# The output projection with its result turned, and the reciprocal row sums spread by two rounded products

## The edit

The row sums: DVE takes the reciprocals of a part in one instruction, copies them rounded to fp32r and subtracts, so that a high and a low part exist; GpSimd multiplies the identity with both in one instruction with broadcast operands (and one more for the front tile); TensorE multiplies a rounded matrix of ones with the high and the low diagonals, over 240 or 368 columns, instead of a plain fp32 product. The projection: w_o stands as the stationary operand and o is moved, so the result has the 256 outputs on the partitions (two blocks) and the 212 tokens along the columns; it is summed in that form. The sum of attention b is turned back by four transposes and added to xn in the middle of the loop; that of attention a is turned back in the experts' loop. The offsets of the start are changed as well.

```diff
@@ -209,6 +209,11 @@
         eng.wait_ge(self.loaded[i % self.ring], 16 * (i // self.ring + 1))
 
 
+def turned_s(G):
+
+    return G["s"][:].rearrange("p u d -> p (u d)")[:, 0:KT * NS].rearrange("p (k n) -> p k n", k=KT)
+
+
 def layer0_attentions(nc, G, a, M):
 
 
@@ -234,19 +239,20 @@
     NPR = 3
     NPB = 4
     LAG = 2
-    PRODUCT = {**{0: -12, 1: -11, 2: -10, 3: -9, 4: -8, 5: -7}, "is": "PRODUCT"}
+    PRODUCT = {**{0: -12, 1: -11, 2: -10, 3: -9, 4: -8, 5: -6}, "is": "PRODUCT"}
     COPY = {**{0: -11, 1: -10, 2: -9, 3: -8, 4: -7, 5: -5}, "is": "COPY"}
     STAT = {**{0: -10, 1: -7, 2: -6, 3: -5}, "is": "STAT"}
-    NORM = {**{0: -8, 1: -5, 2: -4, 3: -3}, "is": "NORM"}
+    NORM = {**{0: -9, 1: -5, 2: -4, 3: -3}, "is": "NORM"}
     ROPE = {**{0: -8, 1: -4, 2: -3, 3: -2}, "is": "ROPE"}
     TURN = {**{0: -6, 1: -3, 2: -2, 3: 0}, "is": "TURN"}
     SPLIT = {**{0: -5, 1: -2, 2: -1, 3: 1}, "is": "SPLIT"}
-    AT_START = {"PRODUCT": (-12, -11, -10, -9, -8, -7), "COPY": (-11, -9, -8, -7, -6, -6), "STAT": (-9, -7, -6, -5), "NORM": (-6, -6, -5, -4), "ROPE": (-6, -4, -2, -2), "TURN": (-6, -4, -2, -2), "SPLIT": (-2, -2, -1, 2)}
+    AT_START = {"PRODUCT": (-12, -11, -10, -10, -8, -7), "COPY": (-11, -9, -8, -7, -7, -6), "STAT": (-9, -7, -6, -5), "NORM": (-6, -6, -6, -4), "ROPE": (-7, -5, -5, -4), "TURN": (-5, -5, -4, -3), "SPLIT": (-2, -2, -1, 1)}
     V_SPLIT, V_LOW, W_SPLIT = -1, -1, (-15, -13)
-    WEIGHTS_AT_START = ((None, -9), (-10, -6))
+    WEIGHTS_AT_START = ((None, -8), (-10, -6))
     O_MUL, O_ADD = 11, 12
-    MASK_FIRST = (4, 6)
-    KEY_GAINS, QUERY_GAINS = (1, 6), 10
+    X2_TURN = TILES * (HKV - 1) + O_MUL + 2
+    MASK_FIRST = (1, 4, 6)
+    KEY_GAINS, QUERY_GAINS = (0, 6), 10
     LAST_PRODUCT = {0: 1, 1: 3, 2: 4, 3: 5}
     ROWS_STAT, ROWS_NORM, ROWS_TURN, ROWS_ROUTE, ROWS_TOP, ROWS_POWER, ROWS_SHARES = 51, 52, 54, 57, 58, 58, 60
     ROUTES = KT * NS
@@ -321,6 +327,8 @@
         fills += [("heads", 4 * i + r, 0) for i, r in at(TURN, s)]
         if group_at(O_MUL, s) is not None:
             fills.append(("out", group_at(O_MUL, s), 0))
+        if s == X2_TURN:
+            fills.append(("x2", 0, 0))
     fill = {f: i for i, f in enumerate(fills)}
     batch_no = {f: sum(x[0] == "batch" for x in fills[:i]) for i, f in enumerate(fills) if f[0] == "batch"}
 
@@ -340,8 +348,10 @@
         PW = FROWS + NT * PCOLS
         pth, ptl = S.sb("pth", [P, 2, PW], F32R), S.sb("ptl", [P, 2, PW], F32R)
         nm, rs, rr = S.sb("nm", [P, 2 * NPR]), S.sb("rs", [P, S_]), S.sb("rr", [P, S_])
-        diag, rsum = S.sb("diag", [P, COLS]), S.sb("rsum", [P, COLS])
+        diag, rsum = S.sb("diag", [P, 2, COLS], F32R), S.sb("rsum", [P, COLS])
+        rparts, ones = S.sb("rparts", [P, S_, 2], F32R), S.sb("ones", [P, P], F32R)
         o, woraw = S.sb("o", [P, REP, NS]), S.sb("woraw", [P, REP, HID])
+        x2t = S.sb("x2t", [P, KT, NS])
         NX = NT + len(SLOTS)
         st, mv = S.sb("st", [P, NX, 6]), S.sb("mv", [P, NX, 2])
         rin, rstd, lnw = S.sb("rin", [P, NX]), S.sb("rstd", [P, NX]), S.sb("lnw", [P, KT])
...
@@ -611,10 +623,12 @@
                 f = fill["sums", q, 0]
                 wait_fill_used(pe, f - NPB)
                 pe.wait_ge(diag_s, q + 1)
-                if with_front(q):
-                    pe.matmul(psP[f % NPB][:, 0:FROWS], G["ones"][0:FROWS, :], diag[0:FROWS, 0:FROWS], start=True, stop=True)
-                pe.matmul(psP[f % NPB][:, FROWS:COLS], G["ones"][0:ROWS, :], diag[0:ROWS, FROWS:COLS], start=True,
-                          stop=True).then_inc(filled, 1)
+                if q == 0:
+                    pe.wait_ge(cleared, 2)
+                lo = 0 if with_front(q) else FROWS
+                for part in range(2):
+                    mm = pe.matmul(psP[f % NPB][:, lo:COLS], ones[:], diag[:, part, lo:COLS], start=part == 0, stop=part == 1)
+                mm.then_inc(filled, 1)
 
             def project(i):
 
@@ -622,10 +636,20 @@
                 pe.wait_ge(o_out, NPART * (i + 1))
                 pe.wait_ge(wo_in, 16 * (i + 1))
                 wait_fill_used(pe, f - NPB)
+                for k in range(KT):
+                    for h in range(REP):
+                        mm = pe.matmul(psP[f % NPB][:, k * NS:(k + 1) * NS], woraw[:, h, k * P:(k + 1) * P], o[:, h, :],
+                                       start=h == 0, stop=h == REP - 1)
+                mm.then_inc(filled, 1)
+
+            def turn_x2():
+
+                f = fill["x2", 0, 0]
+                pe.wait_ge(added, HKV)
+                wait_fill_used(pe, f - NPB)
                 for t, (c, n) in enumerate(SLOTS):
-                    for h in range(REP):
-                        mm = pe.matmul(psP[f % NPB][0:n, t * HID:(t + 1) * HID], o[:, h, c:c + n], woraw[:, h, :],
-                                       start=h == 0, stop=h == REP - 1)
+                    for k in range(KT):
+                        mm = pe.transpose(psP[f % NPB][0:n, t * HID + k * P:t * HID + (k + 1) * P], x2t[:, k, c:c + n], G["ident"][:])
                 mm.then_inc(filled, 1)
 
             def turn_rows(t):
@@ -677,6 +701,8 @@
                     route_rows()
                 if group_at(O_MUL, s) is not None:
                     project(group_at(O_MUL, s))
+                if s == X2_TURN:
+                    turn_x2()
 
         @block.scalar
         def _(act):
...
@@ -942,10 +970,12 @@
             def reciprocals(q):
                 s = last_of[q]
                 dve.wait_ge(probs, s + 1)
-                if with_front(q):
-                    f = s - PT
-                    dve.reciprocal(rr[0:FROWS, f:f + 1], rs[0:FROWS, f:f + 1])
-                dve.reciprocal(rr[0:ROWS, s - PT + 1:s + 1], rs[0:ROWS, s - PT + 1:s + 1]).then_inc(recip, 1)
+                t = slice(s - PT if with_front(q) else s - PT + 1, s + 1)
+                dve.reciprocal(rr[:, t], rs[:, t])
+                dve.drain()
+                dve.tensor_copy(rparts[:, t, 0], rr[:, t])
+                dve.drain()
+                dve.tensor_tensor(rparts[:, t, 1], rr[:, t], rparts[:, t, 0].bitcast(F32), ALU.subtract).then_inc(recip, 1)
 
             def scaled(q):
 
@@ -966,21 +996,27 @@
                 wait_filled(dve, ("out", i, 0))
                 if i:
                     dve.wait_ge(added, i)
+                y = psP[fill["out", i, 0] % NPB][:, 0:KT * NS].rearrange("p (k n) -> p k n", k=KT)
+                dst = x2t[:] if i < HKV else turned_s(G)
+                if i % HKV == 0:
+                    if i:
+                        dve.wait_ge(q_tabs, 1 + 3 * len(SLOTS))
+                    dve.tensor_copy(dst, y).then_inc(added, 1)
                 else:
-                    dve.wait_ge(k_tabs, 6)
-                    dve.wait_ge(q_tabs, 1 + 3 * len(SLOTS))
+                    dve.tensor_tensor(dst, y, dst, ALU.add).then_inc(added, 1)
+
+            def add_x2():
+                wait_filled(dve, ("x2", 0, 0))
+                dve.wait_ge(k_tabs, 6)
+                dve.wait_ge(q_tabs, 1 + 3 * len(SLOTS))
                 for t, (_, n) in enumerate(SLOTS):
-                    y = psP[fill["out", i, 0] % NPB][0:n, t * HID:(t + 1) * HID]
-                    dst = G["x2" if i < HKV else "s"][0:n, t, :]
-                    if i == HKV:
-                        x = dve.tensor_copy(dst, y)
-                    else:
-                        x = dve.tensor_tensor(dst, y, G["xn"][0:n, t, :] if i == 0 else dst, ALU.add)
-                x.then_inc(added, 1)
+                    y = psP[fill["x2", 0, 0] % NPB][0:n, t * HID:(t + 1) * HID]
+                    x = dve.tensor_tensor(G["x2"][0:n, t, :], y, G["xn"][0:n, t, :], ALU.add)
+                x.then_inc(x2_out, 1)
 
             def rows_statistics():
 
-                dve.wait_ge(added, HKV)
+                dve.wait_ge(x2_out, 1)
                 for t, (_, n) in enumerate(SLOTS):
                     dve.bn_stats(M["st"][0:n, t, :], G["x2"][0:n, t, :])
                 dve.drain()
@@ -1014,10 +1050,12 @@
             dve.memset(M["mv"][:], 0.0)
             dve.memset(R["val"][:], 0.0)
             dve.memset(G["mhalf"][:], -0.5)
-            dve.memset(G["ones"][:], 1.0)
+            dve.memset(rs[:], 1.0).then_inc(cleared, 1)
             dve.memset(G["logits"][:], 0.0)
             dve.memset(mv[:], 0.0)
+            dve.memset(G["ones"][:], 1.0)
             dve.drain()
+            dve.tensor_copy(ones[:], G["ones"][:]).then_inc(cleared, 1)
             dve.wait_ge(x_in[0], 16)
             x_statistics(0)
             for t in x_batches[0]:
@@ -1033,6 +1071,8 @@
                     heads_low(i, r)
                 if group_at(O_ADD, s) is not None:
                     add_out(group_at(O_ADD, s))
+                if s == X2_TURN + 1:
+                    add_x2()
                 for i, r in at(NORM, s):
                     if i >= HKV:
                         mean(i, r)
@@ -1127,16 +1167,18 @@
             def diagonal(q):
 
                 s = last_of[q]
```

(46 more changed lines are left out.)

## What the kernel has to compute

```python
x = L0_attn_x                      # 1 x 1024 x 256
xn = _layernorm(x, axis=-1)
s = attention_a(xn)                # 16 heads, 4 key/value heads, D = 128, causal, softmax
g = silu(ffn_b(xn))                # attention_b, + residual, rmsnorm, router, 8 experts, top 2
x = x + s * g
# inside ffn_b:
attn = softmax(scores, axis=-1)
o = einsum('bhqk,bkhd->bqhd', attn, v).reshape(B, S, H * HD)
x = o @ wo + residual              # residual is xn
# then layer 1: xn = layernorm(x); windowed attention * silu(experts with adapters); x = x + s * g
```

## Baseline

| what | value |
|---|---|
| measured times, three runs | 566.76, 570.02, 634.49 us; median 570.02 us |
| the profiled execution | 566.7 us, its slowest core's span 564.9 us |
| TensorE (PE) busy | 513.0 us, 91% |
| DVE busy | 375.8 us, 67% |
| ScalarE (ACT) busy | 308.6 us, 55% |
| GpSimd (POOL) busy | 251.5 us, 45% |
| spans of the eight cores | 559.1 to 564.9 us |

### One profiled run, no edit

The page is one execution under the profiler, slowest core; times in us unless marked ns, Lnnn a source line. Parts: engine busy times, 40 slices in busy tenths (PEclk is TensorE's granted clock), DMA queues, the critical chain, the costliest instruction groups (busy, mean ns, idle before and its releaser), DMA issues. The chain is left out here.

```text
span 564.9 us, 10109 instructions; the slowest of 8 cores (559.1 to 564.9 us)
## 1 busy us (share of the span) xinstructions
PE 513.0 (91%) x3326; PEld 455.8 (81%) x3326; DVE 375.8 (67%) x1036; ACT 308.6 (55%) x779; POOL 251.5 (45%) x317
## 2 busy tenths in 40 slices
PE   1766899999999999999989897999999999879996
PEld 1755788989888888898877786999999997557774
DVE  5666788577577786877866744555897664656552
ACT  2456577476487685894865541446543432124562
POOL 1127369263385585775654202632332232214550
PEclk9999899999999999999989999999999999989999
DMA  5593100110300201101007010799777760000000
GB/s 162 121 168 91 38 1 1 38 58 1 94 2 2 93 2 47 49 2 37 1 2 247 14 38 1 203 239 299 253 253 251 257 184 2 0 1 2 1 2 15
DMA packets 24615, 46.19 MB, mean 82 GB/s; under 512 B 3701, under 2 KB 17405, under 8 KB 24565
## 3 DMA queue, kind: packets, MB, share of 16 engines
q1 hardware_dynamic: 24565, 45.56, 27.6%
HBM read 45.34 MB, written 0.22 MB: 81 GB/s over the span
## 5 line engine op out<-in xcount | busy, mean ns | idle before, releaser
L1772 PE MATMUL e_psU<-m_xt,m_w_raw 128*128 128x212 f32 x448 | 88.8, 342 | 1.9 <-PEq L100 1.9
L1772 PEld LDWEIGHTS e_psU<-m_xt,m_w_raw 128*128 128x128 f32 x448 | 77.5, 189 | 2.4 <-issue 2.3
L767 ACT ACTIVATE l_pth<-l_psP 128x480 fp32r<-128x480 f32 (+2 forms) x104 | 50.6, 536 | 44.4 <-PE l_psP L592 44.0
L1936 POOL TENSOR_TENSOR m_gl<-e_gf,e_gh 128x212 fp32r<-128x212 f32 x56 | 36.4, 652 | 80.6 <-ACT e_gh L1837 80.6
L759 ACT ACTIVATE l_pr<-l_pr,l_nm 120x964 f32<-120x964 f32 (+4 forms) x56 | 56.0, 1001 | 21.6 <-DVE l_nm L933 21.5
L939 DVE TENSOR_TENSOR l_ptl<-l_psP,l_pth 128x480 fp32r<-128x480 f32 (+2 forms) x104 | 59.8, 612 | 4.8 <-ACT l_pth L767 4.6
L933 DVE CUSTOM_DVE_ANT_0 l_pr<-l_psS,g_mask 120x964 f32<-120x964 f32 (+3 forms) x48 | 55.1, 1149 | 10.9 <-PE l_psS L67 10.6
L65 PE MATMUL l_psO<-l_pth,l_vh 128*128 128x240 f32 (+1 forms) x192 | 57.2, 298 | 0.8 <-DVE l_ptl L939 0.8
L65 PE MATMUL l_psJ<-m_wh,m_xh 128*128 128x256 f32 (+2 forms) x148 | 50.3, 340 | 6.0 <-ACT l_vraw L727 3.8
L67 PE MATMUL l_psO<-l_pth,l_vl 128*128 128x240 f32 (+1 forms) x192 | 54.0, 281 | 0.0
L66 PE MATMUL l_psO<-l_ptl,l_vh 128*128 128x240 f32 (+1 forms) x192 | 53.8, 280 | 0.0
(11 more groups left out here) (258 smaller groups left out, 1378.7 us busy)
## 6 DMA issues: line engine op xcount, KB each, us to landing
m_w_raw<-in_w_experts SPq DMA_DIRECT2D x28, 768.0 KB, 5.2
c_w_raw<-in_w_experts SPq DMA_DIRECT2D x8, 384.0 KB, 5.5
c_raw<-in_w_qkv_c SPq DMA_DIRECT2D x8, 328.0 KB, 5.1
m_wraw<-in_w_qkv_b SPq DMA_DIRECT2D x4, 512.0 KB, 4.2
l_woraw<-in_w_o_b SPq DMA_DIRECT2D x4, 512.0 KB, 4.4
m_wraw<-in_w_qkv_a SPq DMA_DIRECT2D x4, 512.0 KB, 5.3
l_woraw<-in_w_o_a SPq DMA_DIRECT2D x4, 512.0 KB, 3.6
c_lr<-in_lora SPq DMA_DIRECT2D x6, 224.0 KB, 9.2
```

What stands on the lines that cost most here:

```text
L767: act.activation(split_probs(pth, s, b), bank_of(s, b), ACT.Copy).then_inc(pt_hi, 1)
L1772: mm = pe.matmul(psU[n % NU][:, j * NS:(j + 1) * NS], W.raw[:, i % W.ring, c:c + P], xt[:, k, :], start=k == 0, stop=k == KT - 1)
L1936: pool.tensor_tensor(gl[:, n % G4, :], gf[:, n % G4, :], gh[:, n % G4, :].bitcast(F32), ALU.subtract).then_inc(g_lo, 1)
```

## Forecast, written ahead of the run

TensorE was taken to bound the first attention stage. Savings of 5.6, 3 and 2 us less about 1 us gave 9.6 us net, perhaps a fifth lost to waits, plus 1 to 3 us from the start: 559 us, range 552 to 566.

## Measured

The edit cost 0.6% of the run time.

The changed kernel takes 571.14 us (median of 20 runs) against 567.26 us for the kernel before (20 runs): ratio 1.006, interval 1.0036 to 1.0084. It is slower by 3.9 us by these medians and by 3.4 us by the ratio, where 559 us was forecast.

A forecast was written before the change was run, and what follows sets the result against it.

The forecast's parts named there:

- every TensorE time that is removed should shorten the kernel nearly one for one: First attention stage: TensorE, busy 39.18 of 40 us, sets the time, so its savings there shorten the kernel about equally.
- a fifth of the gain for new waits: Allowance on the forecast gain: a fifth of it may be lost in new short waits.
- DVE gets about 10 us of small operations in all: First attention stage: two small operations and two drains per part, 0.4 us each time, fit in DVE's idle time.
- The terms of TensorE's saving: Attention stage: projections save 5.6 us, row-sum products 3 us, front-tile parts 2 us; turnings back cost 1 us; net 9.6.
- The reordered start: Between 30 and 60 us: works on some 10 us of idle TensorE, mostly waits for copies and row maxima; gains 1 to 3.
- GpSimd was called even: Row-sum diagonals: one 480-element instruction replaces two of 0.58 us; since 512 elements take 1.29 us, no gain or loss.
- The way to the other side: Drains delay DVE's row maxima 0.5 us in each of 24 parts, the start's order adds waits; gain eaten, 572 us.

## Review

### Why the prediction was wrong

The main cause: the rounded products need the reciprocals as a high and a low part, and the change has DVE make these, with a drain ahead of each, 24 times in the stretch of DVE work between row maxima. The next scores wait for that string, and not for TensorE's own work alone. From a reciprocal to DVE's next work it takes 0.62 us instead of 0.07. Making the two parts on GpSimd instead, with all else of the change kept, brought 562.3 and 563.4 us (the kernel before: 567.2), and the attentions ended at 343.6 us instead of 349.9 (347.7 before). Adding the two operations to the kernel before, into a tile that nothing reads, cost 15.7 us of attention time by itself (582.7 us).

- TensorE is busy in 39.18 of 40 us, so every TensorE time that is removed should shorten the kernel nearly one for one. This is the step that failed. TensorE was full, and DVE's string beside it was as long: behind a projection that ended at 260.01 us DVE worked through copy, scaling, rope, reciprocal and maximum to 264.04, and TensorE through its own work to 264.19, which is the 0.15 us that also lie between a maximum and the next scores where TensorE does wait. Two chains of the same length look in the table of busy times like one engine at 98% and another at 79%. DVE's idle time in that stretch lies at other places, where it waits itself, 2.13 us of it just before that string begins, for the projection. After the change TensorE was busy 37.82 us of 40 and waited 20.0 us for row maxima in all, 11.2 before. In the middle four of the eight groups TensorE's work fell by 4.1 us and they took 2.4 us more. The prediction allowed a fifth of the gain for new waits. Even with the parts made on GpSimd, only 1.2 of 4.0 us of saved work shortened them, and the turned projection with the new offsets alone shortened them by 1.4 us.
- DVE gets about 10 us of small operations in all, which its idle time can hold. The size was near: 0.55 us each time instead of 0.4, and 12.6 us for 24. That it could be held was wrong. A group has seven tiles, counted from 0, and the reciprocals come in tiles 1, 3 and 5. In tile 1 the time could be held: with the offset that makes the maximum of tile 1 first, the new row sums cost 6.0 us of attention time, without that offset 11.7 us. In tiles 3 to 5 it could not: moving the reciprocals behind the maximum there left the group at 38.9 us, as the maximum of the next tile was late instead.
- The terms of TensorE's saving: two rounded products of 240 columns take 0.22 us instead of 0.41, as forecast. A turned projection takes 2.72 us, not 2.56, so it saves 0.54 us a group and not 0.70. By the page TensorE's busy time fell by 6.9 us (513.0 to 506.1), where 9.6 us was forecast.
- The turned projection with the new offsets, the row sums left as before, ended the attentions 2.8 us earlier (ratio 0.9971, interval 0.9923 to 1.0018), and the row sums alone 11.7 us later. So the change is a small gain and a larger loss, of which the offset for tile 1 takes back 5.8 us.
- The reordered start was to bring 1 to 3 us. It is not seen: row maximum 17 (of 56, counted from 0) came 1.4 us earlier on core 2 (133.49 against 134.92 us), but on the mean of the eight cores only 0.1 us earlier (132.25 against 132.35), where the cores of one execution lie 2.5 to 4.3 us apart. No run changed the start alone. GpSimd was called even, and one 480-element instruction takes 0.99 us against two of 0.58 us: about right.
- The way to the other side was named in the prediction, as DVE held up 0.5 us in each of 24 parts, with 572 us; the measured median is 571.1. The mechanism was the right one, but that the numbers lie so near is in part luck: 572 us was worked out from 570.0 us, the median of three times, and so meant 2 us more, where 3.9 us more was measured against 567.3. What was wrong was to leave it outside the range of 552 to 566 us. DVE was weighed by its busy share, where following its string from one hand-over to the next scores would have shown no slack.
- TensorE's clock took a part. At the end of the middle groups TensorE waited 4.0 us for a row maximum on every core, where it had waited 2.7 us before, and then ran at half clock on all eight cores, where it had on four. Near the end of the attentions a wait of 1.19 us (0.75 before) was followed by half clock on four cores (none before), at about 1.5 us each. As an estimate from the cores with and without such a stretch, half clock cost the attentions 2 to 3 us on the mean of the cores, and about 1 us before. The middle groups themselves ran at full clock on every core in both kernels, and their 2.4 us are free of it.
- In the profiled executions the mean span of the eight cores rose by 4.2 us (561.1 to 565.3). The attentions hold 2.2 us of it, the experts 1.5 us and layer 1 0.4 us. The experts took 0.4 us more with the turning back of s in them (120.0 us before, 120.4 with it on the cores that had no other wait). On five cores they took 0.6 to 5.5 us more than that, of which part was waiting for DVE's product of the gate (3.9 us on core 1). Two cores of the kernel before had the same wait, with 1.3 and 2.5 us more. What causes it was not looked into.

The Trainium skill, page "VectorE: DVE Perf Modes", section "The TRN2 errata — SBUF-src ops pay a fixed extra latency per instruction", says that operations with an SBUF source pay a fixed extra latency per instruction, so that many small tiles pay it each time. The traces agree that most of a small operation is fixed: a copy and a subtraction of two columns took 0.17 and 0.16 us, and an operation of 512 columns 0.69 us. Their 0.33 us put the next work off by 0.55 us; the rest stands where the two drains are. The page "FP8 and Floating Point Precision" of the Trainium skill, section "TensorE Precision Notes", states four passes for a true FP32 product; here a plain product of 240 columns took 0.41 us and a rounded one 0.11 us, 3.7 to 1.

### What to carry to other kernels

When one engine is at 98% of a stretch, look at one round of the loop and add up what the second engine does between what it was handed and what it hands back. If that string ends where the first engine's work ends, time taken from the first is worth little, and time added to the second is paid in full wherever the string has no slack. Splitting a small operand into parts cost by the number of instructions here and not by their elements (0.16 us for two columns, 0.69 us for 512), so give it to an engine that stands off that string and waits anyway. To find out whether the order of a queue costs or the work itself, move the work and watch the next two or three hand-overs: a wait that only moves on was not a matter of order.

### What was not expected of the hardware

- Two operations of 128 x 2 elements with their drains cost DVE 0.55 us beyond the reciprocal, and in two of the 24 parts 0.9 us, with 0.44 us in front of the subtraction for which the profile names nothing. Why that happens in some parts only is open.
- GpSimd did the same two operations in 0.24 and 0.20 us, and 480 elements with both operands broadcast in 0.99 us, less than the 1.29 us of its 512 plain ones.
- In the changed kernel a wait of 1.19 us of TensorE near the end of the attentions was followed by a stretch at half clock on four of the eight cores, so that a product of 240 columns was issued every 0.21 us instead of 0.11. Windows of 2 us there on core 2 (us, PE busy, granted clock, DMA):

```profile
340.00:342.00 2.00, 0.81 (x6) 0.99 0.00 0
342.00:344.00 2.00, 2.00 (x11) 0.50 0.00 0
344.00:346.00 2.00, 2.00 (x14) 0.66 0.00 0
```

Half clock is 1.2 GHz of 2.4. From row maximum 55 to the end of the attentions these four cores took 18.0 to 18.3 us and the other four 16.6 us, so it costs about 1.5 us where it comes; the kernel before took 17.4 us on all eight cores and had no such stretch there. Why the same wait is followed by half clock on some cores and not on others is open.
